# Second expert layer: tokens scattered to their sorted places in four groups and read in order, instead of gathered by lists

## The chip, the cores and the metric

The kernel runs on one core of a Trainium2 chip. The metric is the device time of one execution in microseconds. Engines are named as in the profile: PE (TensorE), PEld (its weight loads), DVE (VectorE), ACT (ScalarE), POOL (GpSimd) and SP (SyncE, which here only issues transfers).

## What is computed

Four layers over x of shape (32, 256, 128), each `x = layernorm(x + layer(x))`: relative attention, a mixture of 14 experts with two shared ones, an RWKV block, and attention over the 32 sequences followed by a mixture of 8 experts. The change lies in that last mixture:

```python
x1 = x + attn
hn2 = layernorm(x1, ln2_w, ln2_b).reshape(s * b, h)
logits = hn2 @ router_w.T
rp = jax.nn.softmax(logits, axis=-1)
topw, topi = jax.lax.top_k(rp, K)          # 2 of 8
gates = jnp.sum(jax.nn.one_hot(topi, E, dtype=hn2.dtype) * topw[..., None], axis=1)
hmid = jax.nn.gelu(jnp.einsum('th,ehf->tef', hn2, w1), approximate=False)
y = jnp.einsum('tef,efh->th', hmid * gates[:, :, None], w2)
return x1 + y.reshape(s, b, h)
```

There are 8192 tokens of 128 float32, 256 hidden columns, and 16384 pairs of a token and one of its two experts.

## The kernel before

The program is a row of stages. Each is a block in which every engine has its own instruction stream, and the streams wait for one another by semaphores. `attend_batches` is the attention of the last layer. Its sums stay in SBUF as `groups` and `rows`. `send_to_experts` scores the tokens (`score_tokens`, which also leaves the normalised rows in `ex.z`, 64 tiles of 128 tokens, and has SP write them to DRAM as `tokens`) and chooses the experts (`choose_experts`). `route` computes the experts and the end of the layer. The first expert layer (prefix moe0) uses the same functions.

**The choice.** The pairs are sorted by expert, and each expert's share is rounded up to whole tiles of 128 slots. This is done for `GROUPS` = 2 groups of tokens apart, which gives (8192 + 8 x 127) // 128 = 71 tiles a group and 142 steps. DVE works out the slot of each pair (`ex.slots`, L1275). Then it makes the list of which token stands in which slot: for each part of 4 tiles one comparison L1293 and eight operations L1297 write one-hot matrices, and PE multiplies them (L1175) so that the list comes out in PSUM. It is copied to `ex.taken` (L1322). Group 0's list is made here; group 1's is made in the steps of group 0 by DVE L1617 and L1618 and PE L1461, and POOL waits for it (`listed`) before step 71. The gates (L1300 to L1310) and the table of each step's expert (L1313 to L1324) stand on DVE behind group 0's list.

**The steps.** For each of the 142 tiles POOL takes the 128 rows of `tokens` by an indirect DMA into `rows_sb` (L1398, a ring of `TAKEN` = 8), SP copies the expert's first weights to `w1_now` (L1416), PE turns the tile (L1438), computes the hidden columns (L1447) and the output (L1456), ACT copies the turned tile (L1498) and applies Gelu (L1508), and DVE copies the output (L1559). ACT stores four tiles at a time to `expert_out` in DRAM (`CH` = 4). PE is two to three steps ahead: at step s it turns s + 3, makes hidden s + 2 and output s. There are two banks for turned tiles, two for hidden and three for outputs.

**The combine.** A batch is two tiles of tokens: four indirect gathers on POOL (L1391) fetch the two experts' outputs of each token by slot, and DVE's `combine` (L1566 to L1595, and L1609 five batches later) adds them by gate, adds `groups` and normalises. There are 32 batches and a ring of `GOT` = 4 for the gathers. From step `MIXED` = 86 on POOL issues a take and a gather in turn, and DVE combines a batch every fourth step from step 90. So 56 gathers and 13 combines lie in the steps, 72 gathers and 19 combines behind them. SP writes `out` in four parts (L1429).

These are the lines on POOL that set the order of takes and gathers; `gather(q)` waits for the group's stores, and from batch 4 on for the combine four batches back:

```python
for s in range(STEPS):
    if s == S:
        pool.wait_ge(listed, 1)
    wait_past(pool, turned, s - TAKEN + 1)
    nc.gpsimd.indirect_dma_start(rows_sb[:, s % TAKEN, :], None, c.tokens, ...)
    if out is not None and s >= MIXED:
        gather(s - MIXED)
```

## Time and profile before

| | us |
|---|---|
| median of three runs | 2458.21 |
| lowest and highest | 2455.98, 2464.82 |
| the profiled execution | 2470.09 |
| its span in the trace | 2468.4 |
| busy: PE, DVE, ACT, POOL | 1915.6, 1528.6, 1287.0, 1047.7 |
| choice of the second layer begins | 1960 |
| POOL's first take of the second layer | 2021.78 |
| last step's work on PE ends | 2351 |

A trace row gives the start in us from the span's beginning, the duration, the engine, the line of the kernel, the operation with its output and inputs, the count of merged instructions, and in brackets how long the engine had idled before and what ended that. "remote" and "another core" stand for a semaphore whose sender the profile doesn't name; "issue" is time in which it shows nothing that was waited for. Idle time of an engine that nobody waits for costs nothing. The profile is of one execution.

### The profile page before, as it was taken

Reading aid. Unit: us, or ns where it says so; the run is one execution under the profiler, and the core shown is the slowest. Engines: PE = TensorE matmul, PEld = TensorE weight load, DVE = VectorE, ACT = ScalarE, POOL = GpSimd, SP = SyncE. Lnnn points to the kernel's source line nnn. Section 1 sums busy time; section 2 is a strip of 40 time slices with the busy share of each in tenths; the row PEclk is TensorE's granted clock in tenths of the full one; section 3 lists DMA queues with packets and bytes.
Section 4 is the critical chain, followed back from the end, with each engine's and each line's share of the span. In section 5 each row is a group of like instructions: output and inputs, shape, how many; then the busy total and the mean of one; then the engine's idle time right before and its main releaser. Section 6 shows DMA issues by size and latency. Waiting matters only on the chain. (4 is left out here: it accounts for less than half of the span.)

```text
span 2468.4 us, 52735 instructions
## 1 busy us (share of the span) xinstructions
PE 1915.6 (78%) x16788; PEld 1586.9 (64%) x16788; DVE 1528.6 (62%) x6215; ACT 1287.0 (52%) x3105; POOL 1047.7 (42%) x1285
## 2 busy tenths in 40 slices
PE   7799999999997896888578888599998757755600
PEld 6555555555555886887467777488887757755500
DVE  1578787878886583421279997488887564312345
ACT  3588888888884322344358887344443104433310
POOL 2133333333331315555578885222222115566664
PEclk9899999999998898999889999699999559986655
DMA  7799999999995104555412221000000214543332
GB/s 239 261 310 313 311 312 316 313 311 314 312 314 163 58 1 120 150 155 152 115 29 58 59 60 44 19 1 1 1 1 17 87 36 145 151 116 114 103 87 63
DMA packets 198093, 353.95 MB, mean 143 GB/s; under 512 B 25281, under 2 KB 145857, under 8 KB 196801
## 3 DMA queue, kind: packets, MB, share of 16 engines
q1 hardware_dynamic: 140752, 294.77, 36.7%
q0 software_dynamic: 17664, 36.21, 6.1%
q10 hardware_dynamic: 39408, 19.60, 2.8%
q8 instruction: 143, 2.34, 0.4%
q14 instruction: 126, 1.02, 0.1%
HBM read 165.87 MB, written 145.52 MB: 126 GB/s over the span
## 5 line engine op out<-in xcount | busy, mean ns | idle before, releaser
L1398 POOL DMA_INDIRECT moe_route_rows_sb<-tokens,moe_taken x296 | 280.5, 948 | 288.6 <-PE moe_route_bank L1438 111.7
L177 POOL TENSOR_SCALAR_AFFINE_SELECT heads_raw_relative<-heads_raw_relative 128x508 f32<-128x508 f32 x256 | 166.7, 675 | 499.3 <-ACT heads_raw_relative L562 458.4
L1559 DVE COPY moe_route_y<-moe_route_bank 128x128 f32<-128x128 f32 x296 | 83.3, 290 | 414.5 <-PE moe_route_bank L1456 222.8
L1447 PE MATMUL moe_route_bank<-moe_route_rows_t,moe_route_w_now 128*128 128x128 f32 x1184 | 213.8, 309 | 93.8 <-issue 51.0
L562 ACT COPY heads_raw_relative<-heads_rel_bank 128x768 f32<-128x768 f32 x247 | 198.6, 804 | 125.3 <-PE heads_rel_bank L457 125.1
L1447 PEld LDWEIGHTS moe_route_bank<-moe_route_rows_t,moe_route_w_now 128*128 128x128 f32 x1184 | 180.0, 218 | 106.6 <-issue 105.5
L486 PE MATMUL attend_turn_bank<-ident,attend_score 128*128 128x128 f32 x1536 | 231.2, 286 | 21.0 <-ACT attend_prob_t L568 19.7
L486 PEld LDWEIGHTS attend_turn_bank<-ident,attend_score 128*128 128x128 f32 x1536 | 163.5, 142 | 117.4 <-ACT attend_prob_t L568 68.6
L568 ACT ACTIVATE attend_prob_t<-attend_turn_bank 128x384 f32<-128x384 f32 x512 | 224.8, 500 | 6.6 <-PE attend_turn_bank L486 6.6
L1498 ACT COPY moe_route_rows_t<-moe_route_bank 128x128 f32<-128x128 f32 x296 | 79.0, 267 | 277.8 <-PE moe_route_bank L1438 179.5
L572 ACT ACTIVATE attend_score<-attend_score,attend_extreme 128x128 f32<-128x128 f32 x512 | 215.7, 421 | 9.1 <-DVE attend_extreme L619 8.8
L619 DVE CUSTOM_DVE_ANT_0 attend_score<-attend_score_bank,heads_relative 128x256 f32<-128x256 f32 x512 | 214.8, 420 | 0.0
L1456 PE MATMUL moe_route_bank<-moe_w,moe_route_hid 128*128 x1184 | 201.1, 298 | 2.5 <-ACT moe_route_hid L1508 2.4
L625 DVE TENSOR_SCALAR attend_score<-attend_score,attend_extreme 128x256 f32<-128x256 f32 x512 | 195.5, 382 | 0.0
L616 DVE CUSTOM_DVE_ANT_0 attend_score<-attend_score_bank,heads_relative 128x128 f32<-128x128 f32 x512 | 146.7, 286 | 77.4 <-PE attend_score_bank L457 52.7
L1456 PEld LDWEIGHTS moe_route_bank<-moe_w,moe_route_hid 128*128 128x128 f32 x1184 | 176.8, 214 | 2.9 <-issue 2.9
L2241 POOL TENSOR_TENSOR batch_prob<-batch_e_x,batch_recip 128x512 f32<-128x512 f32 x64 | 67.1, 1048 | 234.5 <-DVE batch_recip L2458 234.5
L457 PE MATMUL attend_score_bank<-heads_qk 32*128 32x256 f32 x1024 | 156.0, 381 | 0.0
L457 PE MATMUL heads_rel_bank<-heads_e,heads_qk 32*128 32x256 f32 x988 | 150.7, 381 | 0.0
L2104 POOL DMA_INDIRECT recur_got<-expert_out,moe_slots x128 | 136.7, 1068 | 32.1 <-issue 32.1
L1391 POOL DMA_INDIRECT moe_route_got<-expert_out,moe_slots x128 | 122.0, 953 | 63.6 <-issue 38.3
L454 PE MATMUL heads_rel_bank<-heads_e,heads_qk 32*128 32x128 f32 x988 | 122.6, 325 | 21.2 <-PEq L59 3.2
(321 smaller groups left out, 5092.1 us busy)
## 6 DMA issues: line engine op xcount, KB each, us to landing
shear<-heads_raw_relative SPq DMA_DIRECT2D x128, 768.0 KB, 5.4
heads_relative<-shear SPq DMA_DIRECT2D x128, 768.0 KB, 6.4
moe_route_w_now<-moe_w SPq DMA_DIRECT2D x296, 129.0 KB
expert_out<-moe_route_y ACTq DMA_DIRECT2D x73, 256.0 KB
qk_heads<-project_qk SPq DMA_DIRECT2D x32, 256.0 KB, 4.0
heads_qk<-qk_heads SPq DMA_DIRECT2D x128, 64.0 KB
tokens<-moe_z SPq DMA_DIRECT2D x8, 1024.0 KB, 3.9
moe_route_rows_sb<-tokens,moe_taken POOLq DMA_INDIRECT x296
```

The costliest lines, as they stand in the source:

```text
L177: m = nc.gpsimd.affine_select(out=future, in_=future, compare_op=ALU.is_ge, fill=-BIG, base=1 - P, pattern=[[0, QUAD], [1, P - 1]], channe ...
L457: mm = nc.tensor.matmul(bank[:, P:W], q[:, P:T], m[:, P:W] if of_rel else m[:, 0:T], start=True, stop=True)
L486: mm = nc.tensor.transpose(bank[:, j * P:(j + 1) * P], score[:, (h - LAG) % RING, j * P:(j + 1) * P], c.ident[:, :])
L562: nc.scalar.copy(raw[:, ring, 2 * half:2 * half + 2, :], r_bank[:, :, 0:W]).then_inc(rel_moved, 1)
L568: nc.scalar.activation(prob_t[:, (h - LAG) % RING, :], bank_of(h)[:, 0:W], ACT.Exp).then_inc(exped, 1)
L572: nc.scalar.activation(score[:, h % RING, 0:P], score[:, h % RING, 0:P], ACT.Identity, bias=extreme[:, h % RING, 0:1], scale=-1.0).then_in ...
L616: nc.vector.tensor_tensor_reduce(score[:, row, 0:P], bank[:, 0:P], rel[:, quad, h % QUAD, 0:P], -SM_SCALE, 3.0e38, ALU.add, ALU.min, extre ...
L619: nc.vector.tensor_tensor_reduce(score[:, row, P:W], bank[:, P:W], rel[:, quad, h % QUAD, P:W], SM_SCALE, -3.0e38, ALU.add, ALU.max, extre ...
L625: nc.vector.tensor_scalar(score[:, h % RING, P:W], score[:, h % RING, P:W], extreme[:, h % RING, 1:2], None, ALU.subtract).then_inc(centre ...
L1398: nc.gpsimd.indirect_dma_start(rows_sb[:, s % TAKEN, :], None, c.tokens, bass.IndirectOffsetOnAxis(ex.taken[:, s // S, s % S:s % S + 1], 0 ...
L1447: mm = nc.tensor.matmul(hid_bank[u][:, k * P:(k + 1) * P], w1_now[r][:, k * P:(k + 1) * P], rows_t[s % DEEP][:, :], start=True, stop=True)
L1456: mm = nc.tensor.matmul(y_bank[s % YS][:, 0:D], hid[s % DEEP][:, k, :], w, start=k == 0, stop=k == 1)
```

## The change

The second layer gets four groups instead of two, (4096 + 1016) // 128 = 39 tiles each and 156 steps, and a function of its own, `route_sorted`. No list of tokens is made for it (`listed` is False): of the choice, all that stood between the slots and the gates falls away, and with it the steps' L1461, L1617 and L1618. A new DRAM tensor `sorted_rows` has a row for each slot. POOL scatters the tiles of `ex.z`, once by the first slot and once by the second, to their rows in it: 128 indirect DMAs, 32 for each group, one behind another. Behind them come the 128 gathers. SP reads three tiles at a time, in order, once all scatters of the group have landed (`sent`). Since no pair is written to the slots that fill up a tile, all of `sorted_rows` is cleared in `attend_batches`. The `tokens` of the second layer are no longer written. The combine of batch t is at step 125 + 5t, so that 7 of 32 lie in the steps. The first expert layer keeps its instructions.

```diff
+        self.sorted_rows = dr("sorted_rows", [SLOT_TILES * P, D])
+        self.cleared = ctx.enter_context(nc.semaphore("sorted_cleared"))
...
-            for k in range(NT // PART):
+            for k in range(NT // PART if ex.listed else 0):
                 sp.wait_ge(z_ready, (k + 1) * PART // GRP)
                 sp.dma_start(token_rows[:, k * PART:(k + 1) * PART, :], ex.z[:, k * PART:(k + 1) * PART, :]
                              ).then_inc(c.tokens_out[ex.name], 16)
...
+            if ex.listed:
+                nc.vector.tensor_scalar(high_i[:, :], ex.slots[:, :], P.bit_length() - 1, None, ALU.arith_shift_right
...
+                for part in range(group // PART):
...
-            for u in range(GROUPS):
+            for u in range(G):
                 p = nc.vector.tensor_tensor(past[:, u, :, :], along(until[0:1, u, :], ex.group_steps), bcast(tile_f[:, u, :], n),
...
+    S, CH, RING, ROWS, GOT, HELD, DEEP = ex.group_steps, 3, 8, 4, 4, 8, 3
...
+    FIRST, EVERY = STEPS - S + 8, 5
...
+    batch_after = lambda s: (s - FIRST) // EVERY if s >= FIRST and (s - FIRST) % EVERY == 0 else None
...
+            pool.wait_ge(c.cleared, 16 * (SLOT_TILES // 4))
+            for q in range(B * per_batch):
+                nc.gpsimd.indirect_dma_start(c.sorted_rows[0:STEPS * P, :], bass.IndirectOffsetOnAxis(ex.slots[:, q:q + 1], 0),
+                                             ex.z[:, q // TOPK, :], None).then_inc(sent[q // per_group], 16)
+            for q in range(B * per_batch):
+                gather(q)
...
+                if s % CH == 0:
+                    q = s // CH
+                    if s % S == 0:
+                        sp.wait_ge(sent[s // S], 16 * per_group)
+                    wait_past(sp, turned, CH * (q - ROWS + 1))
+                    sp.dma_start(rows_sb[:, q % ROWS, :, :], c.sorted_rows[s * P:(s + CH) * P, :].rearrange("(k p) d -> p k d", p=P)
+                                 ).then_inc(rows_in[q % ROWS], 16)
...
+        CLEAR = 4
+        zeros, zeros_set = sb("zeros", [P, CLEAR, D]), sem("zeros_set")
...
+            sp.wait_ge(zeros_set, 1)
+            for k in range(SLOT_TILES // CLEAR):
+                sp.dma_start(c.sorted_rows[k * CLEAR * P:(k + 1) * CLEAR * P, :].rearrange("(k p) d -> p k d", p=P), zeros[:, :, :]
+                             ).then_inc(c.cleared, 16)
+            sp.wait_ge(c.cleared, 16 * (SLOT_TILES // CLEAR))
```

What stands in a row on POOL around the start of the second layer's steps, before (L1398 take, L1391 gather; moe1 is the second layer):

```order
L1379 UNCONDITIONAL_BRANCH
L1398 DMA moe1_route_rows_sb<-tokens,moe1_taken 128x128 x87
L1391 DMA moe1_route_got0<-expert_out,moe1_slots 128x128
L1398 DMA moe1_route_rows_sb<-tokens,moe1_taken 128x128
L1391 DMA moe1_route_got0<-expert_out,moe1_slots 128x128
L1398 DMA moe1_route_rows_sb<-tokens,moe1_taken 128x128
```

And after (L1727 scatter, L1722 gather):

```order
L1712 UNCONDITIONAL_BRANCH
L1727 DMA sorted_rows<-moe1_z,moe1_slots 19968x128 x128
L1722 DMA moe1_route_got0<-expert_out,moe1_slots 128x128 x4
L1722 DMA moe1_route_got1<-expert_out,moe1_slots 128x128 x4
L1722 DMA moe1_route_got2<-expert_out,moe1_slots 128x128 x4
L1722 DMA moe1_route_got3<-expert_out,moe1_slots 128x128 x4
L1722 DMA moe1_route_got0<-expert_out,moe1_slots 128x128 x4
```

POOL no longer takes in step with PE: all scatters come first, and the first gather moves from behind 87 takes to behind 128 scatters.

On DVE in the choice, behind the slots of the second expert, before (L1293 and L1297 repeat eight times, then come the gates):

```order
L1275 CAST moe1_slots<-moe1_choose_slot_f 128x64
L1278 TENSOR_SCALAR moe1_choose_high_int<-moe1_slots 128x128
L1281 CAST moe1_high<-moe1_choose_high_int 128x128
L1283 CAST moe1_choose_slot_all<-moe1_slots 128x128
L1285 SCALAR_TENSOR_TENSOR moe1_low<-moe1_high,moe1_choose_slot_all 128x128
L1293 TENSOR_TENSOR moe1_z<-moe1_low_no,moe1_low 128x1024
L1297 TENSOR_SCALAR moe1_z<-moe1_step_no,moe1_high,moe1_token_no 128x71 x8
```

And after, down to the first output of the steps:

```order
L1288 CAST moe1_slots<-moe1_choose_slot_f 128x64
L1314 TENSOR_TENSOR moe1_choose_gate_sum<-moe1_choose_top 128x64
L1316 TENSOR_SCALAR moe1_choose_gate_sum<-moe1_choose_gate_sum 128x64
L1318 RECIPROCAL moe1_choose_gate_inv<-moe1_choose_gate_sum 128x64
L1324 COPY moe1_gates<-moe1_choose_top 128x64 x2
L1327 TENSOR_TENSOR moe1_choose_past<-moe1_choose_until,moe1_choose_tile_no 1x312 x4
L1331 TENSOR_REDUCE moe1_choose_expert<-moe1_choose_past 1x156
L1333 TENSOR_SCALAR moe1_choose_expert<-moe1_choose_expert 1x156
L1340 CAST moe1_table<-moe1_choose_expert 1x156
```

The gates and the table of experts follow the slots directly.

On DVE between two combines in the steps, before (L1559 output copy, L1566 to L1595 combine):

```order
L1559 COPY moe1_route_y<-moe1_route_bank6 128x128
L1559 COPY moe1_route_y<-moe1_route_bank7 128x128
L1559 COPY moe1_route_y<-moe1_route_bank5 128x128
L1559 COPY moe1_route_y<-moe1_route_bank6 128x128
L1566 SCALAR_TENSOR_TENSOR moe1_route_sum1<-moe1_route_got0,moe1_gates,rows 128x128 x2
```

And after, at steps 126 to 130 (L1860 output copy, L1867 the first line of the combine):

```order
L1860 COPY moe1_route_y<-moe1_route_bank4 128x128
L1860 COPY moe1_route_y<-moe1_route_bank5 128x128
L1860 COPY moe1_route_y<-moe1_route_bank6 128x128
L1860 COPY moe1_route_y<-moe1_route_bank4 128x128
L1860 COPY moe1_route_y<-moe1_route_bank5 128x128
L1867 SCALAR_TENSOR_TENSOR moe1_route_sum1<-moe1_route_got1,moe1_gates,rows 128x128 x2
```

A combine comes after five output copies instead of four, and first at step 125 of 156 instead of step 90 of 142.

## Rows read from the trace of the kernel before

**Rows 1.** Timeline, DVE, from the second expert's slots to the first output copy.

```profile
1987.47 0.20 DVE L1275 CAST moe_slots<-moe_choose_slot_f 128x64 int32<-128x64 f32 x1
...
2015.82 0.22 DVE L1300 TENSOR_TENSOR moe_choose_gate_sum<-moe_choose_top 128x64 f32<-128x64 f32 x1
...
2020.30 0.22 DVE L1324 CAST moe_table<-moe_choose_expert 1x142 int32<-1x142 f32 x1
...
2039.38 0.29 DVE L1559 COPY moe_route_y<-moe_route_bank 128x128 f32<-128x128 f32 x1 [17.68 <-remote]
```

**Rows 2.** Timeline, POOL's takes and PE's steps at the start.

```profile
2021.78 1.09 POOL L1398 DMA_INDIRECT moe_route_rows_sb<-tokens,moe_taken  x1 [59.24 <-POOLq L59]
...
2035.65 0.94 POOL L1398 DMA_INDIRECT moe_route_rows_sb<-tokens,moe_taken  x1 [0.30 <-issue]
...
2024.90 0.48 PE L1438 MATMUL moe_route_bank<-ident,moe_route_rows_sb 128*128 128x128 f32 x1 [5.20 <-DMA moe_route_rows_sb<-tokens,moe_taken]
...
2033.21 0.91 PE L1456 MATMUL moe_route_bank<-moe_w,moe_route_hid 128*128 x4
...
2040.64 0.42 PE L1438 MATMUL moe_route_bank<-ident,moe_route_rows_sb 128*128 128x128 f32 x1
```

**Rows 3.** Windows: from:to, length, busy of PE, PEld, DVE, ACT, POOL; clock, DMA share, GB/s.

```profile
1600.00:1700.00 100.00, 93.52 (x761) 87.10 (x760) 85.46 (x213) 48.59 (x83) 29.27 (x25) 1.00 0.01 1
...
2085.00:2135.00 50.00, 40.11 (x324) 36.92 (x325) 23.02 (x90) 23.58 (x90) 28.01 (x30) 1.00 0.52 153
...
2350.00:2400.00 50.00, 0.81 (x4) 0.52 (x4) 27.23 (x105) 2.52 (x6) 30.49 (x33) 0.51 0.36 88
```

**Rows 4.** Timeline, POOL's pause before the second group, and PE's turns then.

```profile
2143.93 0.94 POOL L1398 DMA_INDIRECT moe_route_rows_sb<-tokens,moe_taken  x1 [5.57 <-DVE moe_taken L1638]
...
2145.42 0.27 PE L1438 MATMUL moe_route_bank<-ident,moe_route_rows_sb 128*128 128x128 f32 x1
...
2146.42 0.27 PE L1438 MATMUL moe_route_bank<-ident,moe_route_rows_sb 128*128 128x128 f32 x1
```

**Rows 5.** Timeline, PE's turns two steps apart while POOL only takes.

```profile
2089.99 0.27 PE L1438 MATMUL moe_route_bank<-ident,moe_route_rows_sb 128*128 128x128 f32 x1
...
2093.42 0.27 PE L1438 MATMUL moe_route_bank<-ident,moe_route_rows_sb 128*128 128x128 f32 x1
```

**Rows 6.** Timeline, PE while POOL takes and gathers; the turns are four steps apart.

```profile
2206.82 1.20 PE L1447 MATMUL moe_route_bank<-moe_route_rows_t,moe_route_w_now 128*128 128x128 f32 x4 [4.61 <-ACT moe_route_rows_t L1498]
...
2208.66 0.42 PE L1438 MATMUL moe_route_bank<-ident,moe_route_rows_sb 128*128 128x128 f32 x1
...
2220.63 0.42 PE L1438 MATMUL moe_route_bank<-ident,moe_route_rows_sb 128*128 128x128 f32 x1
```

**Rows 7.** Timeline, the tail: POOL's first and last gather, DVE's waits, the output.

```profile
2358.42 1.00 POOL L1391 DMA_INDIRECT moe_route_got<-expert_out,moe_slots  x1 [10.87 <-DMA expert_out<-moe_route_y]
...
2446.35 0.95 POOL L1391 DMA_INDIRECT moe_route_got<-expert_out,moe_slots  x1 [0.30 <-issue]
...
2396.67 0.61 DVE L1575 SCALAR_TENSOR_TENSOR moe_route_total<-moe_route_got,moe_gates,moe_route_sum 128x128 f32<-128x128 f32 x2 [4.86 <-issue]
...
2407.87 0.60 DVE L1609 TENSOR_SCALAR rows<-moe_route_total,moe_route_moments,moe_route_rstd 128x128 f32<-128x128 f32 x2 [3.86 <-remote]
...
2460.67 3.38 SPq L1429 DMA_DIRECT2D out<-rows  x4
```

**Rows 8.** Groups by line, 1990 to 2468: count, busy, mean ns, idle before.

```profile
L1398 POOL DMA_INDIRECT moe_route_rows_sb<-tokens,moe_taken x142 | 134.6, 948 | 164.6 <-POOLq L59 59.2 <-DMA moe_route_w_now<-moe_w 44.1 <-PE moe_route_bank L1438 28.4
L1391 POOL DMA_INDIRECT moe_route_got<-expert_out,moe_slots x128 | 122.0, 953 | 63.6 <-issue 38.3 <-DVE moe_route_total L1575 14.5 <-DMA expert_out<-moe_route_y 10.9
...
L1175 PE MATMUL moe_choose_tile_bank<-moe_z 128*128 128x71 f32 x128 | 27.7, 422 | 14.8 <-DVE moe_z L1297 14.8
...
L1297 DVE TENSOR_SCALAR moe_z<-moe_step_no,moe_high,moe_token_no 128x71 f32<-128x71 f32 x64 | 15.1, 310 | 0.0
...
L1293 DVE TENSOR_TENSOR moe_z<-moe_low_no,moe_low 128x1024 f32<-128x1024 f32 x8 | 9.8, 1224 | 2.9 <-PE moe_choose_tile_bank L1175 2.9
```

More of the change, by code:

```diff
@@ L757 @@
 GRP = 4
-GROUPS, TAKEN, LOADED = 2, 8, 4
+TAKEN, LOADED = 8, 4
 SCORED, EARLY = 6, 20
@@ L1167, in _ @@
                 shared_experts(t)
-            for part in range(half // PART):
+            for part in range(group // PART if ex.listed else 0):
                 r = part % 2
@@ L1175, in _ @@
                     mm = nc.tensor.matmul(token_bank[:, 0:S], at_low[r][:, k, :], at_token[r][:, k, :],
-                                          start=part == 0 and k == 0, stop=part + 1 == half // PART and k == COLS - 1)
+                                          start=part == 0 and k == 0, stop=part + 1 == group // PART and k == COLS - 1)
                 mm.then_inc(inverted, 1)
@@ L1223, in _ @@
             dve.wait_ge(ranked, 1)
-            for u in range(GROUPS):
-                s = nc.vector.tensor_copy(per_tile[:, u, :, :], tile_bank[u][:, 0:half * n].rearrange("p (j e) -> p e j", e=n))
+            for u in range(2):
+                for g in range(per * u, per * (u + 1)):
+                    at = (g - per * u) * group * n
+                    s = nc.vector.tensor_copy(per_tile[:, g, :, :],
+                                              tile_bank[u][:, at:at + group * n].rearrange("p (j e) -> p e j", e=n))
             s.then_inc(vector_did, 1)
@@ L1248, in _ @@
             did("begin")
-            nc.vector.tensor_scalar(begin[:, 1, :], begin[:, 1, :], float(ex.group_steps), None, ALU.add).then_inc(vector_did, 1)
+            for g in range(1, G):
+                nc.vector.tensor_scalar(begin[:, g, :], begin[:, g, :], float(g * ex.group_steps), None, ALU.add).then_inc(vector_did, 1)
             did("base")
-            nc.vector.tensor_tensor(gap[:, :, :], scan[:, :, :, half - 1], count[:, :, :], ALU.subtract).then_inc(vector_did, 1)
+            nc.vector.tensor_tensor(gap[:, :, :], scan[:, :, :, group - 1], count[:, :, :], ALU.subtract).then_inc(vector_did, 1)
             did("gap")
@@ L1284, in _ @@
[L1284 to L1299 removed]
+                dve.wait_ge(made, begun + 2 + k)
@@ new lines, in _ @@
+            if ex.listed:
+                nc.vector.tensor_scalar(high_i[:, :], ex.slots[:, :], P.bit_length() - 1, None, ALU.arith_shift_right
+                                        ).then_inc(vector_did, 1)
+                did("high_int")
+                nc.vector.tensor_copy(high[:, :], high_i[:, :]).then_inc(vector_did, 1)
+                did("high")
+                nc.vector.tensor_copy(slot_all[:, :], ex.slots[:, :]).then_inc(vector_did, 1)
+                did("slot_all")
+                nc.vector.scalar_tensor_tensor(out=low[:, :], in0=high[:, :], scalar=-float(P), in1=slot_all[:, :],
+                                               op0=ALU.mult, op1=ALU.add).then_inc(vector_did, 1)
+                did("low")
+                dve.wait_ge(c.tokens_out[ex.name], 16 * 4)
+                for part in range(group // PART):
+                    r, cols = part % 2, slice(part * COLS, (part + 1) * COLS)
+                    wait_past(dve, inverted, part - 1)
+                    nc.vector.tensor_tensor(at_low[r][:, :, :], along(low_no[:, :], COLS), bcast(low[:, cols], P), ALU.is_equal
+                                            ).then_inc(lows_done, 1)
+                    for k in range(COLS):
+                        col = part * COLS + k
+                        s = nc.vector.tensor_scalar(at_token[r][:, k, :], step_no[:, 0:S], high[:, col:col + 1], token_no[:, col:col + 1],
+                                                    ALU.is_equal, ALU.mult)
+                    s.then_inc(valued, 1)
@@ L1320, in _ @@
             did("last_expert")
-            dve.wait_ge(inverted, half // PART)
-            nc.vector.tensor_copy(ex.taken[:, 0, :], token_bank[:, 0:S])
-            nc.vector.memset(ex.table[:, GROUPS * ex.group_steps:], 0)
-            nc.vector.tensor_copy(ex.table[:, 0:GROUPS * ex.group_steps], expert[:, :, :].rearrange("p g s -> p (g s)"))
+            if ex.listed:
+                dve.wait_ge(inverted, group // PART)
+                nc.vector.tensor_copy(ex.taken[:, 0, :], token_bank[:, 0:S])
+            if ex.table_len > G * ex.group_steps:
+                nc.vector.memset(ex.table[:, G * ex.group_steps:], 0)
+            nc.vector.tensor_copy(ex.table[:, 0:G * ex.group_steps], expert[:, :, :].rearrange("p g s -> p (g s)"))
 def route(nc, c, ex, shared, func, hidden_bias, extra, out):
@@ L2545, in build @@
         with ExitStack() as second:
-            ex = Experts(nc, second, "moe1", 8, a["w1_1"], a["w2_1"], Choice(nc, second, "moe1"))
+            ex = Experts(nc, second, "moe1", 8, 4, False, a["w1_1"], a["w2_1"], Choice(nc, second, "moe1"))
             send_to_experts(nc, c, ex, None, a["ln2_w"], a["ln2_b"])
-            route(nc, c, ex, None, ACT.Gelu, True, groups, out)
+            route_sorted(nc, c, ex, ACT.Gelu, groups, out)
 def kernel(**inputs):
```

338 lines of the change are left out of this document (271 added, 67 removed).

## Prediction

> **What bounds the kernel now.** I read the end of the program first, since the change touches only the second expert layer (and a clearing ahead of it), and asked at each stretch which engine is waited for. In the choice of experts, the slots of all tokens are ready at 1987.67, yet POOL starts its first indirect DMA only at 2021.78 [rows 1, 2]. Between them lie the list of tokens (L1293, L1297, L1175) and the gates and the table of experts. Then come 142 steps of PE, ended by 2351 [rows 3], and a tail of gathers and combines to 2468.4.
>
> The steps need reading with care, since PE isn't their limit everywhere. Where POOL stood still (it idled 5.57 us until 2143.93), turns follow each other in 1.00 us [rows 4]. Where POOL issues two takes and then waits for PE, two steps take 3.43 us, 1.72 each [rows 5]. Where it issues a take and a gather in each step, four take 11.97 us, 2.99 each, with PE idle 4.61 us for ACT's copy [rows 6]. POOL is not what they lack there: it is eight takes ahead and itself waits. At the start it is plainest: POOL issued twelve takes without a pause from 2021.78 to 2036.6, PE had finished the first outputs by 2034, but DVE took the first of them at 2039.38, after 17.68 us of idling that no engine of the profile ends, and turn 5 began at 2040.64 [rows 1, 2]. So while indirect DMAs are issued back to back, the other engines see each other's signals late. I take this as the rule for the new stage, though it is an inference: the rows show the coincidence, not the cause.
>
> In the tail, POOL bounds: 64 gathers from 2358.42 to 2446.35, 1.40 us each with their waits, and 22 us from the last one to the end [rows 7].
>
> **The change part by part.** All sums are made on the profiled span, 2468.4. The profiled execution took 2470.09, 1.7 more, and is 11.9 above the median of the runs, so a span less 10.2 is the time I forecast.
>
> *1. No list.* Eight L1293 (1.224 us), 64 L1297 (0.310) and the four small operations after the slots go: with their waits that is the stretch from 1987.67 to 2015.82 [rows 1, 8]. PE's 128 matmuls L1175 ran beside them. What stays is the gates and the table, 4.7 us to 2020.52, somewhat more for 156 steps than for 142, and 1.3 us to POOL's start. The per-group copies and adds come in four pieces instead of two, and three start-up casts go; I put this at nothing (0.2 us for a small operation as L1275, six more, three fewer). POOL starts at 1994.0, 27.8 earlier.
>
> *2. Clearing and token writes.* Forty writes of 256 KB, 10.5 MB, lie in the attention stage, where DMA moves 1 GB/s and PE is busy for 93 of 100 us [rows 3]. At the 153 GB/s seen in the steps [rows 3] they take 69 us, and POOL's only other duty there, the memset, comes first. Cost nothing; without that cover it would be those 69 us ahead of the first scatter. The four writes of the tokens that go were hidden too.
>
> *3. Scatter before reading.* Before, the first take led to a turn in 3.12 us [rows 2]. Now all 32 scatters of group 0 stand ahead: 32 x 1.25 = 40 us from 1994.0 to 2034. No scatter is in the trace; I price it as the takes and gathers of the same 128 rows of 512 bytes (948 and 953 ns plus 0.30 to the next) [rows 7, 8], bounds 1.0 and 1.4 us. Landing and SP's read of three tiles take a further 6: between one indirect DMA's way to a turn and two of them. First turn 2040 instead of 2024.9. So half of the gain of 1 is given back at once.
>
> *4. Steps beside scatters.* POOL now issues 96 more scatters without any wait, until 1994 + 160 = 2154, landed by 2157. It is more continuous than in any phase of before. I take 3.0 us a step, as in [rows 6] and as at the start (turns 0 to 5 in 15.7 us, 3.15 each [rows 2]): 117 / 3.0 = 39 steps. Bounds: 1.0 [rows 4] and 6.0 (every step waits the 4.61 us and works 1.4). The group's rows are there in time at all of these rates. SP's read of 192 KB per three steps replaces three takes and doesn't change what it moves.
>
> *5. First gathers.* POOL follows with the 16 gathers of batches 0 to 3, 20 us, another 7 steps (they wait for the store of group 0's last tiles, which is due at about that time). It then stands, since batch 4 waits for combine 0, which DVE does only at step 125: 46 steps are done at 2177.
>
> *6. Steps alone.* 79 steps to step 125 with no indirect DMA. [rows 4] say 1.00; a step now has no list matmuls, but SP's reads go on, and I take 1.1: 87 us, to 2264. Bounds 1.0 and 1.4.
>
> *7. Last 31 steps.* One combine and four gathers for five steps. POOL's load is 0.8 a step, less than the 1 of [rows 5] with 1.72 and far less than the 2 of [rows 6] with 2.99. But a combine of DVE lies between the copies, and I take 1.8: 56 us, to 2320. Bounds 1.0 and 2.99. The 14 steps that four groups add (156 for 142) are counted in 6 and 7; at 1.1 they cost 15.
>
> *8. Tail.* Only combines 0 to 6 are done in the steps, so the gathers of batches 10 to 31 remain, 88 against the 72 of before. At the pace of [rows 7] 88 x 1.40 = 123, and 22 to the end: 2465.
>
> Span 2465, less 10.2: **2455 us**, 0.1% below the median. Of what 1 saves (28), 3 takes 15; 4 to 7 bring the steps' end 30 earlier; and the tail, which had 117 us after the steps, has 145.
>
> The row of 17.68 us is where a rule of the Trainium skill speaks against this sum. "SBUF — State Buffer", section "SBUF: two separate sides", says that DMA ports and engine ports are disjoint, so that a DMA cannot be slowed by a compute operation, nor the reverse. By it step rates wouldn't depend on POOL's queue, which is the third rival below; the trace disagrees, as [rows 1] and [rows 6] show, and I go by those.
>
> **The rivals.** *The scatters delay less.* A scatter brings nothing into SBUF, and steps in flight don't wait for it. With the 1.72 of [rows 5] in 4 and 5, 68 + 12 steps are done at 2177, the other 45 end at 2227, the last 31 at 2283; with 145 that is 2428, **2418 us**. For it: in [rows 5] POOL was issuing for 2.5 of 3.43 us and the delay was small. Against it: there POOL paused after each two, and signals came through in the pauses; the scatters have none.
>
> *The last group is slow.* At step 125 POOL is in step with DVE: a combine holds the copies, PE's outputs wait for them in three banks, and the four gathers then make DVE's own signals late, as at 2396.67 and 2407.87, where it idled 4.86 and 3.86 us between its own operations [rows 7]. With 2.99 a step the last 31 take 93 instead of 56 and the time is **2492 us**. It decides from 2.2 us a step on, where the 0.5% is passed. For it: [rows 6] are the only steps with combines in the trace. Against it: there POOL's load was two and a half times as high.
>
> *Steps don't feel POOL at all.* 1.1 us throughout: 106 steps at 2157, 125 at 2178, the last at 2212, and with 145 the span is 2357, **2347 us**. The rows speak against it, and only a delay that comes from the takes' writes into SBUF rather than from POOL's issuing would bring it about.
>
> A smaller one: scatters at 1.4 us instead of 1.25 move POOL's end by 19 us, in which 6 steps go where 17 could: +12.
>
> **How the numbers follow.** The forecast, 2455, has a chance of 0.42, with a range of its own of 2443 to 2470 (3.9 instead of 3.0 in part 4 gives +10; 1.0 instead of 1.1 in part 6 gives -8). The delay as in [rows 5], 2418: 0.27, spread over 2395 to 2442. The slow last group, 2492: 0.26, of which I put more than half below 2492, since rates between 2.2 and 2.99 give 2467 to 2492. No delay, 2347: 0.05. For 8 in 10 I leave out the last of these, the lower end of the second (0.06) and the upper end of the third (0.09): 2400 to 2492. A measurement of this kernel can tell about 0.5% from no change, that is 2446 to 2470. Faster: 0.05 + 0.27 + 0.12 of the forecast's lower side = 0.44. Same: 0.30 of the forecast and 0.01 of the slow last group = 0.31. Slower: 0.25.
>
> **What would show it.** Parts 1 and 3: POOL's first scatter near 1994 and the first turn L1764 near 2040. Part 4: PE's turns at the last scatter; turn 39 right near 2157, turn 68 means the second case, turn 106 the last. Part 5 and 6: POOL idle from about 2174 until DVE's first combine, with turns 1.1 apart and the granted clock at 1.00. Part 7: time between turns 125 and 155, 56 us right, 93 the slow group. Part 8: 88 gathers after the last step. The sum would be wrong as a whole if indirect writes into DRAM are dearer than reads, so that scatters take well over 1.4 us, or if the clearing isn't over when POOL asks for it.

## The result: 2502 us, slower by 1.7%

| | before | changed |
|---|---|---|
| median of eight runs each, us | 2457.78 | 2502.02 |
| lowest and highest | 2454.31, 2465.71 | 2498.45, 2504.37 |
| span of the profiled execution | 2468.4 | 2503.1 |

The ratio is 1.017, with a 95% interval of 1.0154 to 1.0186. The forecast was 2455, the range 2400 to 2492: the time lies above both.

The choice of experts went as worked out. This is the timeline of the changed kernel, POOL's first scatter and its last, its first gather, the first gather that waited for a combine, the last gather, and the output:

```profile
1987.57 1.09 POOL L1727 DMA_INDIRECT sorted_rows<-moe_z,moe_slots  x1 [31.75 <-POOLq L59]
...
2148.37 0.96 POOL L1727 DMA_INDIRECT sorted_rows<-moe_z,moe_slots  x1 [0.30 <-issue]
...
2203.87 0.99 POOL L1722 DMA_INDIRECT moe_route_got<-expert_out,moe_slots  x1 [54.54 <-DMA expert_out<-moe_route_y]
...
2314.35 1.01 POOL L1722 DMA_INDIRECT moe_route_got<-expert_out,moe_slots  x1 [90.72 <-DVE moe_route_total L1876]
...
2482.64 0.95 POOL L1722 DMA_INDIRECT moe_route_got<-expert_out,moe_slots  x1 [0.30 <-issue]
...
2495.41 3.37 SPq L1754 DMA_DIRECT2D out<-rows  x4
```

POOL starts 34 us earlier than in [rows 2]; 6.4 of that are earlier stages that ran shorter in this execution (the slots were ready at 1981.1 instead of 1987.5; in the executions profiled below the first scatter began between 1980.7 and 1993.9), and 27.8 is the list that is gone. The scatters follow at 1.265 us. But then POOL waits 54.54 us for outputs to be stored, and 90.72 us for the first combine. The steps are what is late. This is the timeline of one of them, PE, ACT and DVE without PE's weight loads, at turn 7:

```profile
2066.55 0.27 ACT L1811 COPY moe_route_rows_t<-moe_route_bank 128x128 f32<-128x128 f32 x1 [11.45 <-DMA moe_route_w_now<-moe_w]
2066.91 1.20 PE L1773 MATMUL moe_route_bank<-moe_route_rows_t,moe_route_w_now 128*128 128x128 f32 x4 [18.92 <-issue]
2067.90 1.06 PE L1782 MATMUL moe_route_bank<-moe_w,moe_route_hid 128*128 x4
2068.76 0.42 PE L1764 MATMUL moe_route_bank<-ident,moe_route_rows_sb 128*128 128x128 f32 x1
2077.74 0.63 ACT L1820 ACTIVATE moe_route_hid<-moe_route_bank,moe_route_w_now 128x128 f32<-128x128 f32 x2 [10.93 <-DMA expert_out<-moe_route_y]
...
2089.17 0.29 DVE L1860 COPY moe_route_y<-moe_route_bank 128x128 f32<-128x128 f32 x1 [24.43 <-remote]
2091.97 0.27 ACT L1811 COPY moe_route_rows_t<-moe_route_bank 128x128 f32<-128x128 f32 x1 [13.60 <-DMA moe_route_w_now<-moe_w]
2092.33 1.20 PE L1773 MATMUL moe_route_bank<-moe_route_rows_t,moe_route_w_now 128*128 128x128 f32 x4 [23.16 <-issue]
```

Read it as a relay. PE has done the hidden columns by 2068.1; ACT applies Gelu to them at 2077.74, 9.6 us later. PE has the output by 2069.0 (matmuls overlap in the rows); DVE copies it at 2089.17, 20 us later. PE has turned the tile by 2069.2; ACT copies it at 2091.97, 22.8 us later. But PE starts 0.36 us after ACT began that copy. So it is PE's signals that arrive late, in the order in which they were given, while ACT's signal to PE arrives at once. The trace also holds the moment at which each update of a semaphore was recorded (some records are missing), and it says the same: PE's three updates of this turn were recorded 9.61, 20.18 and 22.77 us after the end of the matmul that makes them, and 0.01 us after it when the steps run alone, from 2170 to 2200. The whole round takes 25.4 us, the time of 20 scatters, for 3 us of work. The names in the brackets mislead: the transfers named had long been done.

The windows show the two regimes, beside the scatters and alone (columns as in [rows 3]):

```profile
2045.00:2130.00 85.00, 9.04 (x36) 7.55 (x36) 0.88 (x3) 3.57 (x12) 64.60 (x68) 0.50 0.18 60
2170.00:2200.00 30.00, 29.63 (x263) 29.25 (x261) 8.16 (x29) 23.83 (x88) 0.00 (x0) 1.00 0.80 246
```

In 85 us PE was busy for 9, with DMA busy for 0.18 of the time, so no bandwidth was short. Alone, PE is busy for 29.63 of 30. These are PE's turns 0 and 1, 5, 6, 8, 10, 11, 49 to 53 and 125 (some left out):

```profile
2031.78 0.69 PE L1764 MATMUL moe_route_bank<-ident,moe_route_rows_sb 128*128 128x128 f32 x2 [61.69 <-DMA moe_route_rows_sb<-sorted_rows]
...
2038.44 0.27 PE L1764 MATMUL moe_route_bank<-ident,moe_route_rows_sb 128*128 128x128 f32 x1
...
2047.58 0.42 PE L1764 MATMUL moe_route_bank<-ident,moe_route_rows_sb 128*128 128x128 f32 x1
...
2094.18 0.42 PE L1764 MATMUL moe_route_bank<-ident,moe_route_rows_sb 128*128 128x128 f32 x1
...
2144.78 0.42 PE L1764 MATMUL moe_route_bank<-ident,moe_route_rows_sb 128*128 128x128 f32 x1
...
2165.96 0.42 PE L1764 MATMUL moe_route_bank<-ident,moe_route_rows_sb 128*128 128x128 f32 x1
...
2206.20 0.27 PE L1764 MATMUL moe_route_bank<-ident,moe_route_rows_sb 128*128 128x128 f32 x1
2208.26 0.27 PE L1764 MATMUL moe_route_bank<-ident,moe_route_rows_sb 128*128 128x128 f32 x1
2221.57 0.42 PE L1764 MATMUL moe_route_bank<-ident,moe_route_rows_sb 128*128 128x128 f32 x1
2229.79 0.42 PE L1764 MATMUL moe_route_bank<-ident,moe_route_rows_sb 128*128 128x128 f32 x1
2231.71 0.42 PE L1764 MATMUL moe_route_bank<-ident,moe_route_rows_sb 128*128 128x128 f32 x1
...
2306.57 0.27 PE L1764 MATMUL moe_route_bank<-ident,moe_route_rows_sb 128*128 128x128 f32 x1
```

The crawl is not there from the start. Turns 0 to 5 took 6.7 us, though POOL had been scattering without a pause since 1987.57; turn 6 came 9.1 us after turn 5, and turns 7 to 11 came 21 to 25 us after one another. Nor does it end with the last scatter: that began at 2148.37, and PE's two updates of 2145 were recorded at 2161.7 and 2163.7. The 16 gathers from 2203.87 to 2223.6 stopped the steps a second time: three steps took 23 us. So gathers do it as scatters do.

### The profile page after: what moved, and what is told of

Its sections match the earlier page's. It is cut to its first block and busy times, and to the rows that moved or that the text cites. A ratio compares the mean times of both kernels' runs of the same rounds, so it can differ in the third digit from the quotient of the medians.

```text
span 2503.1 us, 52573 instructions
## 1 busy us (share of the span) xinstructions
PE 1850.5 (74%) x16658; PEld 1529.8 (61%) x16658; DVE 1476.2 (59%) x6031; ACT 1295.6 (52%) x3143; POOL 1039.7 (42%) x1269
## 5 line engine op out<-in xcount | busy, mean ns | idle before, releaser
L1860 DVE COPY moe_route_y<-moe_route_bank 128x128 f32<-128x128 f32 x156 | 43.2, 289 | 315.6 <-remote 186.2
L1773 PE MATMUL moe_route_bank<-moe_route_rows_t,moe_route_w_now 128*128 128x128 f32 x624 | 106.0, 296 | 144.8 <-issue 99.6
L1722 POOL DMA_INDIRECT moe_route_got<-expert_out,moe_slots x128 | 122.7, 958 | 211.6 <-DVE moe_route_total L1876 115.2
L1414 POOL DMA_INDIRECT moe_route_rows_sb<-tokens,moe_taken x154 | 146.3, 950 | 121.3 <-PE moe_route_bank L1454 78.3
L1773 PEld LDWEIGHTS moe_route_bank<-moe_route_rows_t,moe_route_w_now 128*128 128x128 f32 x624 | 89.7, 207 | 150.1 <-issue 149.2
L1727 POOL DMA_INDIRECT sorted_rows<-moe_z,moe_slots x128 | 123.1, 962 | 70.4 <-issue 38.7
L1820 ACT ACTIVATE moe_route_hid<-moe_route_bank,moe_route_w_now 128x128 f32<-128x128 f32 x312 | 97.8, 365 | 104.4 <-DMA expert_out<-moe_route_y 68.3
```

The costliest lines, as they stand in the source:

```text
L1722: nc.gpsimd.indirect_dma_start(got[t % GOT][:, m, :], None, c.expert_out[0:(q // per_group + 1) * S * P, :], bass.IndirectOffsetOnAxis(ex. ...
L1727: nc.gpsimd.indirect_dma_start(c.sorted_rows[0:STEPS * P, :], bass.IndirectOffsetOnAxis(ex.slots[:, q:q + 1], 0), ex.z[:, q // TOPK, :], N ...
L1773: mm = nc.tensor.matmul(hid_bank[u][:, k * P:(k + 1) * P], w1_now[r][:, k * P:(k + 1) * P], rows_t[s % DEEP][:, :], start=True, stop=True)
```

## The experiments

Where a ratio stands with its interval, the time is the median of two to six executions; elsewhere it is a single one, the profiled one. The kernels ran on several chips, on which the kernel before took between 2456 and 2472 us, so single times that differ by less than about 20 us say little. "Turn n" is PE's transpose number n of the second layer, counted from 0. The code is that of the changed kernel unless a base is named, and it is shown in part where "..." stands.

**Is it the scatters at all?** The first kernel leaves 96 of them out.

```diff
-            for q in range(B * per_batch):
+            for q in range(per_group):
                 nc.gpsimd.indirect_dma_start(c.sorted_rows[0:STEPS * P, :], ...
...
-                    if s % S == 0:
+                    if s == 0:
                         sp.wait_ge(sent[s // S], 16 * per_group)
```

> Left out: the scatters of groups 1 to 3 (96 of 128); their tiles are read as cleared zeros. Theory A (while POOL issues indirect DMAs back to back, PE's signals reach ACT, DVE and SP late, whatever the transfers carry): with the scatters gone the steps run from turn 5 at about 2040 at 1.0 us, the ten steps that took from 2047 to 2166 take 10, and the time falls from 2502 by about 115 to 2385. Theory B (the steps are held by their own transfers, SP's reads of sorted rows from DRAM or the weight copies, and the scatters only stand beside them): the time stays within 20 of 2502.

2390.26 us, as theory A gave. Turns 5 to 14 took 9.4 us instead of 131.4. Theory B, the steps' own transfers, is out: they moved 244 GB/s from 2045 to 2085, four times what they moved beside the scatters.

**What did the overlap bring?** The second lets no step begin before the last scatter has landed.

```diff
-                    if s % S == 0:
-                        sp.wait_ge(sent[s // S], 16 * per_group)
+                    if s == 0:
+                        for g in range(G):
+                            sp.wait_ge(sent[g], 16 * per_group)
```

> SP waits for all 128 scatters before the first tile, so no step overlaps a scatter. Theory A: only about ten steps were got through beside the scatters, so the first turn moves from 2032 to about 2157 and the time rises by no more than 10, to 2505 to 2512. Theory B: the slow start repeats after the scatters, and the time rises by over 100.

2507.37 us, where the kernel before took 2472 on the same chip: 1.014, against the changed kernel's 1.017. Turn 0 came at 2150.8 and turn 14 at 2165.5, 180.1 us after the first scatter; in the changed kernel turn 14 came at 2169.9, 182.3 after it. So to start the steps 119 us earlier had won nothing.

**Does pacing help?** The third sends one scatter for each turned tile.

```diff
             for q in range(B * per_batch):
+                wait_past(pool, turned, q - per_group + 1)
                 nc.gpsimd.indirect_dma_start(c.sorted_rows[0:STEPS * P, :], ...
```

> Scatter q of groups 1 to 3 waits until q - 31 tiles are turned, one scatter to a step. Theory A1 (the delay needs issue without pauses): as in the list phase of before, 1.7 us a step, so 96 steps take 165 us from 2032; turn 125 comes at about 2245 instead of 2309, and the time is about 2440. Theory A2 (each indirect DMA costs the steps its whole 1.26 us at any pace): 96 steps take 217 us, turn 125 comes at about 2297, and the time is about 2490.

2439.28 us, ratio to before 0.9878 (0.9824 to 0.9932): against the changed kernel's 1.017, by a wait that only holds POOL back. The steps took 1.62 us each between turns 14 and 38, and turn 125 came at 2244. PE's updates were recorded up to 2.5 us late. The wait is what the takes of before had in their ring of eight.

**A busy POOL, or its transfers?** The fourth has memsets in place of the 96 scatters.

```diff
...
+            for q in range(per_group, B * per_batch):
+                wait_past(pool, junked, q - per_group)
+                nc.gpsimd.memset(junk[:, :], 0.0).then_inc(junked, 1)
```

> Left out: the scatters of groups 1 to 3, as in the first of these; in their place POOL does 96 memsets of 128x1024 (970 ns by the trace), so POOL is as busy but issues no transfer. Theory A-dma (it is the making or moving of the indirect transfers that delays signals): like the kernel with the scatters left out, near 2385. Theory A-busy (a POOL that never pauses is enough): the steps crawl again until about 2150 and the time is near 2500.

2383.13 us, with steps of 1.07 us. POOL was busy for 37.70 of 40 us, PE didn't feel it, and no update of PE was recorded more than 0.01 us late (window of this kernel):

```profile
2045.00:2085.00 40.00, 39.20 (x346) 38.58 (x345) 10.31 (x37) 31.61 (x116) 37.70 (x41) 1.00 0.83 255
```

**Indirect transfers, or any that POOL issues?** The fifth makes the 96 plain.

```diff
...
+            for q in range(per_group, B * per_batch):
+                at = q // per_group * S + q % per_group
+                nc.gpsimd.dma_start(c.sorted_rows[at * P:(at + 1) * P, :], ex.z[:, q // TOPK, :]
+                                    ).then_inc(sent[q // per_group], 16)
```

> The 96 scatters of groups 1 to 3 become plain transfers issued by POOL, each of the same 64 KB tile to one contiguous tile of the sorted rows (so the rows don't stand in their sorted places). Theory A-software (any transfer whose descriptors POOL makes delays the signals): the steps crawl until about 2150 as in the changed kernel, time 2480 to 2510. Theory A-indirect (only the indirect form with its 128 scattered rows does it): the steps run at about 1.0 to 1.7 us, time 2390 to 2440.

2399.39 us. The same bytes went out at 2.4 times the pace, one in 0.53 us, and DMA moved more than in any other of these kernels, yet the steps took 1.4 us between turns 10 and 34 (timeline and window of this kernel). What the plain transfers cost is another thing than late signals: PE's updates were recorded 0.01 us after its work, PE and DVE waited for transfers, and the DMA engines were busy throughout (share 1.03).

```profile
2029.91 20.22 POOL L1731 DMA_DIRECT2D sorted_rows<-moe_z  x38
```

```profile
2045.00:2080.00 35.00, 28.09 (x222) 25.19 (x222) 6.72 (x25) 20.72 (x74) 35.00 (x67) 1.00 1.03 304
```

**Is it the load, or how it comes?** Two kernels with 96 scatters each. One sends bursts of eight for eight turned tiles; the load is the paced one's.

```diff
             for q in range(B * per_batch):
+                if q >= per_group and q % 8 == 0:
+                    pool.wait_ge(turned, q - per_group + 8)
```

> The scatters of groups 1 to 3 are paced by bursts of eight: eight in a row, then none until eight more tiles are turned. The load is that of the paced kernel (2439). Theory A-continuity (during a burst the steps stand, after it they run): 8 steps in 10 + 8 = 18 us, 2.25 each, 216 us for 96 steps, time about 2487. Rival (only the average rate counts): 1.7 a step and about 2440.

2496.3 us, a little over the 2487 of continuity: 2.3 us a step between turns 14 and 38. The average rate is not what counts. But the steps don't stand for a whole burst: in the one from 2052.2 to 2062.0 turns came at 2052.7, 2053.7, 2054.7 and 2056.7, and only the next at 2063.3. The delay takes a few microseconds to build, and is gone soon after the burst.

The other puts a memset of about 1 us before each scatter, and waits for no step.

```diff
+                if q >= per_group:
+                    wait_past(pool, junked, q - per_group)
+                    nc.gpsimd.memset(junk[:, :], 0.0).then_inc(junked, 1)
                 nc.gpsimd.indirect_dma_start(c.sorted_rows[0:STEPS * P, :], ...
```

> Before each of the 96 scatters POOL does one memset of 128x1024 (about 1 us) and waits for nothing of the steps: POOL is never idle, but indirect DMAs are 2.3 to 2.5 us apart, until about 2260. Theory A-spacing (it is enough that the indirect DMAs are apart): steps at 1.3 to 1.7 us, step 125 is reached before the scatters end, combine 0 waits for the gathers behind them, time about 2465. Theory A-idle (signals pass only while POOL waits): the steps crawl until 2260, time 2590 or more.

2462.34 us. POOL never rests, its scatters are 2.10 us apart, and PE is busy for 28.28 of 30 us (timeline and window):

```profile
2061.45 0.96 POOL L1731 DMA_INDIRECT sorted_rows<-moe_z,moe_slots  x1 [0.16 <-issue]
2062.41 0.97 POOL L1730 MEMSET moe_route_junk<- 128x1024 f32 x1
2063.55 0.96 POOL L1731 DMA_INDIRECT sorted_rows<-moe_z,moe_slots  x1 [0.17 <-issue]
```

```profile
2040.00:2070.00 30.00, 28.28 (x242) 27.14 (x241) 7.26 (x27) 22.27 (x81) 27.52 (x30) 1.00 0.85 257
```

So neither a pause nor a wait is needed, only distance. That the time isn't lower is POOL's own pace: the last scatter of group 1 ended at 2100.1, while turn 38 had come at 2076.8; turn 39, the first of group 1, came at 2101.9.

**How much distance?** The same with smaller memsets, 128x512 and 128x256, these also before the first 28 gathers, and with the first combine at step 120.

```diff
-    FIRST, EVERY = STEPS - S + 8, 5
+    FIRST, EVERY = 120, 5
...
+            def apart():
+                wait_past(pool, junked, apart.n)
+                nc.gpsimd.memset(junk[:, :], 0.0).then_inc(junked, 1)
+                apart.n += 1
```

> Each scatter of groups 1 to 3 and each of the first 28 gathers has a memset of 128x512 ahead of it (about 0.5 us), so that they stand about 1.6 us apart instead of 1.26, and the first combine is at step 120 instead of 125. With 2.1 us apart the steps ran at 1.1 us. Theory S1 (1.6 us apart is enough too): POOL sets the pace: scatters end at 2030 + 157 = 2187, steps by 2235, 28 gathers by 2233, 100 more in 126 us, 22 to the end: about 2383. Theory S2 (the delay comes back gradually as the distance shrinks, 1.7 us a step at this distance): the steps end at about 2300 and the time is about 2430 to 2450.

> The same with a memset of 128x256 (about 0.25 us): 1.4 us apart. Theory S1 (any other instruction between two indirect DMAs is enough): scatters end at 2164, steps by 2212, the time is about 2355. Theory S2 (the distance counts, and 1.4 us is near the 1.26 of the changed kernel): steps of 3 us and more, the time is 2450 to 2500.

At 1.67 us 2406.87, ratio to before 0.9746 (0.9714 to 0.9778), between the two theories' figures, with steps of 1.38 us. At 1.46 us 2489.53, ratio 1.0079 (1.0056 to 1.0103), with 5.1 us a step between turns 5 and 14. Windows of the two, 1.67 first:

```profile
2045.00:2130.00 85.00, 70.73 (x555) 66.84 (x556) 17.21 (x61) 50.99 (x186) 76.55 (x103) 0.94 0.76 233
```

```profile
2045.00:2130.00 85.00, 32.10 (x131) 26.51 (x129) 4.08 (x14) 13.07 (x44) 75.41 (x117) 0.53 0.30 94
```

A fifth of a microsecond between indirect DMAs more than halves PE's work in the same 85 us. In the denser of the two, PE's three kinds of update were recorded 1.3, 2.7 and 3.2 us after its work (medians over the same 85 us), those of ACT and DVE 0.01 us.

**What in the transfer?** Two kernels as dense as the changed one, one with half the bytes in as many pieces (into a DRAM tensor of their own), and one with half the pieces and half the bytes.

```diff
...
-                                             ex.z[:, q // TOPK, :], None)
+                                             ex.z[:, q // TOPK, 0:part], None)
```

> The 96 scatters of groups 1 to 3 carry only the first 64 columns of each row, to a DRAM tensor of their own (the steps read cleared rows for them): 128 rows of 256 bytes each instead of 512, so half the bytes in as many pieces, issued as fast. Theory D (the number of pieces or of transfers counts, not their bytes): the steps crawl as in the changed kernel, time 2490 to 2510. Theory Y (the bytes count): the steps run at 1.0 to 1.7 us beside them, time 2400 to 2430.

```diff
+                n = P if q < per_group else P // 2
...
-                                             ex.z[:, q // TOPK, :], None)
+                                             ex.z[0:n, q // TOPK, :], None)
```

> The 96 scatters of groups 1 to 3 carry only the first 64 of their 128 rows of 512 bytes: half the pieces and half the bytes in as many transfers (the other rows are read as zeros). Theory D1 (pieces count): the steps run at 1.0 to 1.7 us, time 2380 to 2430, if POOL's issue isn't shorter than about 1 us. Theory D2 (transfers count, whatever they carry): the steps crawl, time 2490 or more.

2507.12 and 2495.72 us: the steps crawl in both. Halving the pieces shortens POOL's instruction only from 0.96 to 0.90 us (timeline and window of the second kernel), and PE is busy for 6.78 of 85 us:

```profile
2070.09 0.90 POOL L1728 DMA_INDIRECT sorted_rows<-moe_z,moe_slots  x1 [0.30 <-issue]
```

```profile
2045.00:2130.00 85.00, 6.78 (x27) 5.66 (x27) 0.88 (x3) 3.30 (x11) 63.51 (x71) 0.50 0.14 35
```

**Dense transfers of both kinds.** One plain transfer before each scatter.

```diff
+                if q >= per_group:
+                    nc.gpsimd.dma_start(c.spare[q * P:(q + 1) * P, :], ex.z[:, q // TOPK, :]).then_inc(spared, 16)
                 nc.gpsimd.indirect_dma_start(c.sorted_rows[0:STEPS * P, :], ...
```

> All 128 scatters as in the changed kernel, and before each of the last 96 one plain transfer that POOL issues too (64 KB to a spare DRAM tensor, about 0.53 us of issue by the run with plain transfers), so POOL issues transfers without a pause but its indirect ones stand about 1.8 us apart. Theory I (it is the distance between indirect DMAs that counts): steps at 1.1 to 1.4 us, group 3 is scattered at about 2030 + 96 x 1.8 = 2203, turn 125 at about 2220, time about 2425. Theory T (any transfers that POOL makes count, if they are dense): the steps crawl until 2203, time 2540 or more.

2435.95 us, steps of 1.14. Twice the transfers of the changed kernel from POOL, and no crawl: the indirect ones stand 1.85 us apart (timeline of this kernel):

```profile
2060.11 0.98 POOL L1731 DMA_INDIRECT sorted_rows<-moe_z,moe_slots  x1 [0.30 <-issue]
2061.09 0.57 POOL L1730 DMA_DIRECT2D spare<-moe_z  x1
2061.96 0.98 POOL L1731 DMA_INDIRECT sorted_rows<-moe_z,moe_slots  x1 [0.30 <-issue]
```

All of it in one table. The step time is between turns 14 and 38, in group 0, where no rows are waited for; where a star stands, between 5 and 14 or 10, since the scatters end before turn 38 (for the plain transfers between 10 and 34). The two kernels with memsets of 512 and 256 also have the first combine at step 120, which doesn't bear on these steps.

| distance of indirect DMAs, us | filled with | us a step | time | before on that chip |
|---|---|---|---|---|
| none | nothing | 1.09 | 2390 | 2472 |
| none | memsets | 1.07 | 2383 | 2472 |
| none | plain transfers | 1.4* | 2399 | 2472 |
| 2.10 | memset 1024 | 1.11 | 2462 | 2472 |
| 1.85 | a plain transfer | 1.14 | 2436 | 2468 |
| 1.67 | memset 512 | 1.38 | 2407 | 2468 |
| one a step, in twos to fours | wait for turns | 1.62 | 2439 | 2472 |
| bursts of eight | wait for turns | 2.3 | 2496 | 2472 |
| 1.46 | memset 256 | 5.1* | 2490 | 2468 |
| 1.265 | nothing | 21* | 2502 | 2458 |
| 1.27, half rows | nothing | 19* | 2507 | 2456 |
| 1.20, half the rows | nothing | 23* | 2496 | 2456 |

**Can both queues be filled?** From the paced kernel, the gathers brought into the steps.

```diff
-    FIRST, EVERY = STEPS - S + 8, 5
+    FIRST, EVERY = 50, 5
...
+            for s in range(STEPS):
+                t, m = divmod(s - (FIRST - 10), EVERY)
+                due = t >= 0 and m < per_batch
+                if s < (G - 1) * per_group or due:
+                    pool.wait_ge(turned, s + 1)
+                if s < (G - 1) * per_group:
+                    scatter(per_group + s)
+                if due:
+                    gather(done)
+                    done += 1
```

> The paced kernel (one scatter a turned step) with the gathers brought forward: from step 40 on four gathers in five steps, each waiting for its step's turn, and combines at step 50 + 5t, so 22 of 32 lie in the steps. Theory A1 (pauses let the signals through; paced indirect DMAs cost the steps part of their time): 40 steps at 1.7, 56 at 2.6, 60 at 1.5 = 304 us from 2035, then 32 gathers after the last stores, 70 us: about 2410. Rival (at 1.8 indirect DMAs a step POOL never pauses and the steps crawl as in the changed kernel): well over 2440, up to 2550.

2429.39 us, ratio 0.9825 (0.9793 to 0.9857). It gains about 10 us on the paced kernel, which the overlapping intervals of the ratios don't settle, and not the 29 expected: turns 53 to 96, where 1.8 indirect DMAs come to a step, took 2.90 us each instead of 2.6. At 1.8 a step the waits seldom space POOL out; from 2110 on it issued at least ten in a row (timeline of this kernel):

```profile
2110.14 0.99 POOL L1727 DMA_INDIRECT sorted_rows<-moe_z,moe_slots  x1 [0.30 <-issue]
2111.43 0.98 POOL L1722 DMA_INDIRECT moe_route_got<-expert_out,moe_slots  x1 [0.30 <-issue]
...
2121.68 0.98 POOL L1727 DMA_INDIRECT sorted_rows<-moe_z,moe_slots  x1 [0.31 <-issue]
```

The kernel with 1.67 us between its indirect DMAs is 22 us faster; it has fewer gathers in its steps.

**Does the tail suffer too?** From the spaced kernel (1.67 us), a ring of eight batches instead of four.

```diff
...
-    S, CH, RING, ROWS, GOT, HELD, DEEP = ex.group_steps, 3, 8, 4, 4, 8, 3
+    S, CH, RING, ROWS, GOT, HELD, DEEP = ex.group_steps, 3, 8, 4, 8, 8, 3
```

> The kernel spaced by 128x512 memsets (2407) with a ring of eight batches for the gathers instead of four. In its tail POOL waited 15.5 us in seven places for a combine. Theory R (those waits are due to the short ring): the tail's gathers go at 1.26 us, time about 2393. Theory A (with nothing to wait for, POOL issues its gathers back to back, DVE's signals to itself come later, and the combines fall behind): no gain or a loss, 2405 to 2440.

2422.46 us, ratio 0.982 (0.9782 to 0.9858): slower than with four. Steps 125 to 155 took 79 us instead of 58. In both kernels the gathers that have no memset begin while steps are left; with four batches POOL issued eight of them and had to wait for a combine, with eight batches it issued 28 in a row, from 2240.7 to 2274.5, and three turns there came 8, 14 and 18 us after one another. In the tail POOL's waits for a combine didn't go; they grew (us in total, times, longest; this kernel, then the one with four):

```profile
POOL moe_route_got L1723 <- DVE moe_route_total L1887: 23.6, 5, 13.1
```

```profile
POOL moe_route_got L1723 <- DVE moe_route_total L1887: 15.5, 7, 3.7
```

Theory A holds in sign: buffers that let POOL run ahead let it issue more densely. A part of it is visible: in the changed kernel's tail DVE's own signals were late as well: its updates were recorded up to 5.0 us after its work, 0.6 on average. How much of the tail's 1.40 us a gather is due to that no run here separates.

## Why the prediction failed

*Parts 1 and 2 were right.* POOL's first scatter came 6.5 us after the last slots, as summed, and the clearing, issued from 1553.9 to 1588.8 at the start of the attention stage, shows no sign of having held anything up: from 1540 to 1620 PE was busy for 53.97 us, with the kernel before at 48.06, and from 1600 to 1700 for 93.53, as in [rows 3]. It took about 36 us at 277 GB/s, half of the 69 that the prediction gave it.

*Part 3 was right.* Scatters cost 1.265 us each, inside the bounds and next to the take's 1.25. The first turn was at 2031.8; 2040 less the 6.4 us of the earlier start would be 2033.6.

*Part 4 is the step that failed.* It took 3.0 us for the cost of a step beside the scatters and got 39 steps done by 2157; measured were 21 us a step between turns 5 and 10, three and a half times the upper bound of 6.0, and turn 10 came only at 2144.8. The mechanism was the right one, late signals beside dense indirect DMAs, and its size was wrong, because none of the rows it was read from shows a POOL without a brake and the delay fully built. In [rows 5, 6] the ring of eight makes POOL wait whenever PE is late; that is a brake which the change took away. The stretch at the start [rows 2] has no brake, but the 15.7 us between turns 0 and 5 are an average over two regimes: turns 0 to 4 came within 7.2 us, before the delay had built up, and the next took 8.5. The changed kernel begins alike, with turns 0 to 5 in 6.7 us. What was worth reading there was the 17.68 us of [rows 1]: DVE received nothing until POOL's takes were over. PE's update for turn 4 was recorded 6.87 us late. The prediction took a cost for each step from a stretch of five, while the delay builds up and then stays for as long as POOL issues without a pause.

*Part 5 had the same mistake.* The 16 gathers were to let 7 steps through in 20 us; three came through in 23.

*Parts 6 and 7.* Alone the steps took 1.0 to 1.05 us instead of 1.1. The last 31 took 53.5 us (turn 125 to PE's end at 2360.1) instead of 56. The slow last group didn't come; its condition, over 2.2 us a step, was far off at 1.7.

*Part 8 was right.* 143 us from PE's end to the end of the span, against 145 in the sum.

The account of the 38 us between 2465 and 2503.1: 6.4 less for the earlier start; 32.6 more for 31 steps that were missing when the first gathers should have ended (15 instead of 46, at 1.05); 20 more, since the gathers then came at a time of their own and stopped the steps again; 4 less in the 79 steps alone; 2.5 less in the last 31, and 2 less in the tail. Together that is 37.7.

*The rivals.* "The scatters delay less" reasoned that a scatter brings nothing into SBUF; the direction didn't matter, scatters and gathers both stop the steps. "Steps don't feel POOL at all" came with the rule of the Trainium skill ("SBUF — State Buffer", section "SBUF: two separate sides"). For the data the runs don't speak against it: with 304 GB/s beside the steps PE and DVE waited mostly for transfers, with PE's signals on time, and half the bytes changed nothing. What was late was the engines' signals, of which that rule doesn't speak; so it could not decide the case.

The change itself does what it was summed to do, and its scatters are no dearer than the takes. With the scatters and the first 28 gathers held 1.67 us apart, and the first combine at step 120, the same structure takes 2407 us, 2.5% less than the kernel before; the same kernel with 1.46 us between them gives that and more back.

## What to carry to other kernels

A ring that makes an engine wait is also a brake. Before a change removes one, look for what else the engine's density held down, and read the price of the unbraked case only from stretches in which nothing braked; an average over a stretch in which the delay is still building hides it. When engines idle with "remote", or with a transfer named that was long done, compare the end of the sender's work with the start of the receiver's. If they are many microseconds apart, look at what POOL issues at that time, and test it by putting something cheap between.

## What the runs showed of the hardware

Beside indirect DMAs that POOL issued every 1.20 to 1.265 us, PE's signals to ACT and DVE came 10 to 23 us late, and a step took 19 to 25 us instead of 1.0. At 1.46 us a step took 5.1, at 1.67 it took 1.38, and from 1.85 on the effect was under 0.1 us a step. Bytes (64 or 32 KB), pieces (128 or 64) and direction made no difference; memsets didn't do it, nor did plain transfers issued by POOL every 0.53 us, whose cost of 0.35 us a step came with signals on time. ACT's signals weren't late in any record; DVE's were on time in the steps, and up to 5.0 us late in the tail, between its own operations.

The delay built up within about 3 to 7 us of steps and dense indirect DMAs running together, and outlasted the last scatter by 12 to 14 us. That looks like a backlog, but of what stays open. It isn't a backlog of the indirect DMAs by themselves: after 38 of them in a row, at 2035, PE's updates were still recorded 0.01 us after its work. No run shows why PE's signals are held and ACT's are not.
